# A graph layer's edge loop: paired first products, and a segment sum over 32-node windows in four column groups

**Profile.** One profiled execution on the slowest core, in us unless ns is written; L12 is line 12 of the kernel. 1 busy time (PEld: TensorE's weight loads), 2 busy tenths in 40 slices (PEclk: granted clock), 3 DMA queues, 4 the chain that ended last, 5 costly groups with the idle time before them and its releaser, 6 DMA issues.

```text
span 2059.2 us, 27377 instructions
## 1 busy us (share of the span) xinstructions
PE 1724.6 (84%) x7894; PEld 1135.5 (55%) x7894; DVE 690.8 (34%) x1389; ACT 313.0 (15%) x462; POOL 1530.9 (74%) x1619
## 2 busy tenths in 40 slices
PE   6887898788878898788888888889888888887986
PEld 4555565455555565455555555556555555554654
DVE  3533333333333333333333333343333333334432
ACT  1111111111111211111111111121111111112211
POOL 5777777777777777777777777777777777777774
PEclk7988878988889788988889888888888889889886
DMA  7232222223232332323223232233223223232321
GB/s 272 73 84 73 83 75 83 83 73 84 73 83 76 97 84 73 83 74 84 80 76 84 74 83 73 84 95 84 83 73 85 74 83 83 74 84 75 103 76 48
DMA packets 86200, 174.10 MB, mean 85 GB/s; under 512 B 42838, under 2 KB 43996, under 8 KB 86044
## 3 DMA queue, kind: packets, MB, share of 16 engines
q0 software_dynamic: 51584, 105.75, 20.3%
q1 hardware_dynamic: 33292, 64.73, 9.3%
q10 hardware_dynamic: 1296, 3.28, 0.4%
HBM read 167.21 MB, written 6.42 MB: 84 GB/s over the span
## 4 chain that ended last, share of the span: by engine, by line
POOL 57%; issue 22%; PE 16%; DVE 2%; POOLq 1%; DMA 1%; ACT 1%; DVEq 0%; ACTq 0%; SPq 0%
POOL hl_src L345 57%; PE w_ps L452 4%; PE agg_ps L473 4%; PE h_ps L461 4%; PE w_ps L450 1%; PE node_ps L514 1%; DVE stats L649 1%; DMA hl_src<-hl_table,idx_sb 1%; POOLq L354 0%; DVE hl_y L644 0%; ACT hl_y L407 0%; PE w_ps L439 0%; POOLq L357 0%; PE node_ps L452 0%; DVE msg_sb L622 0%
## 5 line engine op out<-in xcount | busy, mean ns | idle before, releaser
L345 POOL DMA_INDIRECT hl_src<-hl_table,idx_sb x1612 | 1525.0, 946 | 506.5 <-issue 489.5
L473 PE MATMUL agg_ps<-onehot,msg_sb 128*128 128x128 f32 x3224 | 538.6, 321 | 295.5 <-issue 237.9
L622 DVE TENSOR_TENSOR msg_sb<-w_ps,hl_src 128x512 f32<-128x512 f32 x403 | 278.5, 691 | 1190.5 <-DMA hl_src<-hl_table,idx_sb 1084.1
L473 PEld LDWEIGHTS agg_ps<-onehot,msg_sb 128*128 128x128 f32 x3224 | 485.7, 231 | 332.6 <-issue 315.7
L461 PE MATMUL h_ps<-rbf_sb,We_sb 64*128 64x512 f32 x806 | 535.8, 749 | 15.4 <-DVE split_rows L576 12.8
L452 PE MATMUL w_ps<-We_sb,h_sb 128*128 128x128 f32 x3224 | 547.3, 321 | 0.0
L390 ACT ACTIVATE h_sb<-h_ps,be_sb 128x512 f32<-128x512 f32 x403 | 276.9, 687 | 1658.2 <-PE h_ps L461 1658.1
L452 PEld LDWEIGHTS w_ps<-We_sb,h_sb 128*128 128x128 f32 x3224 | 461.5, 221 | 109.7 <-issue 109.7
L591 DVE TENSOR_TENSOR onehot<-const_ps,rel 128x512 f32<-128x512 f32 x403 | 274.4, 681 | 14.1 <-issue 13.9
L450 PEld LDWEIGHTS w_ps<-split_rows,ones 3*128 3x128 bf16 x403 | 37.3, 93 | 369.4 <-issue 369.4
L461 PEld LDWEIGHTS h_ps<-rbf_sb,We_sb 64*128 64x128 f32 x806 | 137.0, 212 | 74.6 <-issue 32.0
(11 more groups left out here) (52 smaller groups left out, 86.7 us busy)
## 6 DMA issues: line engine op xcount, KB each, us to landing
rbf_sb<-in_rbfT SPq DMA_DIRECT2D x101, 512.0 KB, 3.6
hl_src<-hl_table,idx_sb POOLq DMA_INDIRECT x1612, 2.5
xT_h2T<-in_xT SPq DMA_DIRECT2D x7, 448.0 KB, 6.0
x_sb<-in_x_rows SPq DMA_DIRECT2D x1, 3136.0 KB, 12.5
hl_table<-hl_y SPq DMA_DIRECT2D x12, 256.0 KB, 2.8
out<-hl_y ACTq DMA_DIRECT2D x4, 512.0 KB, 3.1
idx_sb<-in_srcT SPq DMA_DIRECT2D x101, 8.0 KB
dst_i<-in_dstT SPq DMA_DIRECT2D x1, 806.0 KB, 5.3
```

What stands on the lines that cost most here:

```text
L345: pool.indirect_dma_start(hl_src[:, out_slot, t * H:(t + 1) * H], None, hl_table[:, :], bass.IndirectOffsetOnAxis(ap=slot_tile, axis=0)).t ...
L473: last = pe.matmul(ps, msg_sb[:, place, t * H:(t + 1) * H], onehot[:, place, t * WIN:(t + 1) * WIN], start=(t == 0), stop=(t == TILES - 1))
L622: dve.tensor_tensor(msg_sb[:, place, :], w_ps[place][:, :], hl_src[:, j, :], ALU.mult).then_inc(msg_ready, 1)
```

**Old kernel.**

| | us |
|---|---|
| time, median of 3 (2061.09 to 2064.44) | 2062.13 |
| span of the profiled execution | 2059.2 |
| TensorE busy | 1724.6 (84%) |
| VectorE busy | 690.8 (34%) |
| ScalarE busy | 313.0 (15%) |
| GpSimd busy | 1530.9 (74%) |

**Task.**

```python
w   = silu(rbf @ We1 + be1) @ We2 + be2           # 206250 edges, 64 -> 128 -> 128
m   = w * (h[src] @ Wlin)                         # rows gathered by source node
agg = segment_sum(m, dst, num_segments=6250)      # dst is sorted
out = silu(agg @ Wn1 + bn1) @ Wn2 + bn2
x   = layernorm(h + (h + out))                    # eps 1e-05
```

**Patch.**

- The first products of two supertiles are issued one behind the other, on the two row halves of the array (64 rows each), into two PSUM banks.
- The window of a supertile is 32 nodes. Each tile's one-hot (32 columns) is the stationary side, and its product lands on 32 partitions of one bank, so that four tiles fill four column groups. ScalarE copies that bank to SBUF, and a product with a constant 0/1 matrix `fold` adds the four groups into a window of 32 nodes; it is issued one supertile later.
- The loop body is 12 supertiles and not 8; the ring of gathered rows has 6 slots and not 8; rbf and indices are loaded into three slots. The node parts lie elsewhere and have 3, 4, 3 and 3 groups; they use the banks of the first products, and the `x` rows are loaded into `hl_y` once the table is stored.
- The bias product has 128 rows (zeros but for three) instead of 3.

```diff
-BODY = 8
-WIN = 128
+BODY = 12
+SLOTS = 6
+WIN = 32
+WIDE = 128
...
-    for it in (LOOPS // 3, 2 * LOOPS // 3, LOOPS - 4):
-        passed = (it * BODY + SPLIT_AT) * NPAD // NSUP - WIN
+    for it in (LOOPS // 3, 2 * LOOPS // 3, LOOPS - 3):
+        passed = (it * BODY + SPLIT_AT) * NPAD // NSUP - WIDE
...
-        hl_src = sb("hl_src", [P, BODY, TILES * H], F32)
+        hl_src = sb("hl_src", [P, SLOTS, TILES * H], F32)
...
-        split_rows = sb("split_rows", [3, 2, ROWS * H], BF16)
-        ones3 = sb("ones3", [3, P], BF16)
+        split_rows = sb("split_rows", [P, 2, ROWS * H], BF16)
+        ones3 = sb("ones3", [P, P], BF16)
...
-        agg_ps = [bank("agg_ps0")[:, 0:WIN], bank("agg_ps1")[:, 0:WIN]]
-        node_ps = [bank("node_ps0"), bank("node_ps1")]
+        part_ps = bank("part_ps")[:, 0:WIDE]
+        agg_ps = bank("agg_ps")[:, 0:WIN]
+        node_ps = h1_ps
...
# SyncE
-            load_chunk(1, 1)
-            sp.dma_start(x_sb[:, :], x_rows).then_inc(x_loaded, 16)
+            for c in range(1, CHUNKS):
+                load_chunk(c, c)
+            sp.wait_ge(table_stored, 16 * NGRP)
+            sp.dma_start(hl_y[:, :], x_rows).then_inc(x_loaded, 16)
...
# GpSimd
-                if not at_first(it, j, BODY):
+                if not at_first(it, j, SLOTS):
                     pool.reg_add(rows_used, rows_used, 1)
                     pool.wait_ge(table_stored, 16 * NGRP)
                     pool.wait_ge(msg_ready, rows_used)
                 for t in range(TILES):
                     col = (j % CHUNK) * TILES + t
-                    gather(idx_sb[:, slot, col:col + 1], j, t, gathered[j])
+                    gather(idx_sb[:, slot, col:col + 1], j % SLOTS, t, gathered[j % SLOTS])
...
# ScalarE
             def step(it, j):
+                n = nth(it, j)
+                if to_come(it, j) > 2:
+                    silu(it, j + 2)
+                act.wait_ge(part_ready, n + 1)
+                if not at_first(it, j, 2):
+                    act.wait_ge(agg_ready, n - 1)
+                act.activation(part_sb[:, j % 2, :], part_ps, ACT.Copy).then_inc(part_copied, 1)
...
# TensorE
-            def first_product(it, j):
-                half = j % 2
-                if (j % CHUNK) == 0:
-                    pe.wait_ge(rbf_loaded[(j // CHUNK) % 2], turn(it, j, BODY) * 16)
-                if not at_first(it, j, 1):
+            def first_products(it, j, count):
+                q = j % BODY
+                if q % CHUNK == 0:
+                    pe.wait_ge(rbf_loaded[q // CHUNK], (it + j // BODY) * 16 + 16)
+                if not at_first(it, j, 2):
                     pe.wait_ge(silu_done, nth(it, j))
-                pe.matmul(h1_ps[:, :], We1_sb[half * K:(half + 1) * K, :], rbf_of(j),
-                          start=True, stop=True).then_inc(h1_ready, 1)
+                for i in range(count):
+                    pe.matmul(h1_ps[i][:, :], We1_sb[i * K:(i + 1) * K, :], rbf_of(q + i),
+                              start=True, stop=True).then_inc(h1_ready, 1)
...
-            def segment_sum(ps, place, done):
+            def window_parts(it, j):
+                n, place = nth(it, j), j % 2
+                pe.wait_ge(onehot_ready, n + 1)
+                pe.wait_ge(msg_ready, n + 1)
+                if not at_first(it, j, 1):
+                    pe.wait_ge(part_copied, n)
                 for t in range(TILES):
-                    last = pe.matmul(ps, msg_sb[:, place, t * H:(t + 1) * H],
-                                     onehot[:, place, t * WIN:(t + 1) * WIN], start=(t == 0), stop=(t == TILES - 1))
-                last.then_inc(done, 1)
+                    last = pe.matmul(part_ps[t * WIN:(t + 1) * WIN, :],
+                                     onehot[:, place, t * WIN:(t + 1) * WIN],
+                                     msg_sb[:, place, t * H:(t + 1) * H], start=True, stop=True)
+                last.then_inc(part_ready, 1)
+
+            def window_sum(n, place):
+                pe.wait_ge(part_copied, n + 1)
+                if not (isinstance(n, int) and n < 1):
+                    pe.wait_ge(added, n)
+                pe.matmul(agg_ps, part_sb[:, place, :], fold[:, :], start=True, stop=True)\
+                  .then_inc(agg_ready, 1)
...
             def step(it, j):
-                if to_come > 2:
-                    first_product(it, j + 2)
-                if to_come > 1:
+                left_over = to_come(it, j)
+                if j % 2 == 0 and left_over > 2:
+                    first_products(it, j + 2, min(2, left_over - 2))
+                if left_over > 1:
                     second_product(it, j + 1)
-                window_sum(it, j)
+                if not at_first(it, j, 1):
+                    window_sum(nth(it, j) - 1, 1 - j % 2)
+                elif j == 0:
+                    pe.wait_ge(fold_ready, 1)
+                window_parts(it, j)
...
# VectorE
-                make_onehot(place, rel[:, bass.ds(n * TILES, TILES)], onehot_ready)
+                make_onehot(onehot[:, place, :], WIN, rel[:, bass.ds(n * TILES, TILES)], onehot_ready)
...
                 cols = aggT[:, bass.ds(start, WIN)]
-                dve.tensor_tensor(cols, agg_ps[place], cols, ALU.add).then_inc(added, 1)
+                dve.tensor_tensor(cols, agg_ps, cols, ALU.add).then_inc(added, 1)
```

More of the change, by code:

```diff
@@ L54, in build_gnn_layer @@
     TAIL = NSUP - LOOPS * BODY
+    CHUNKS = BODY // CHUNK
     NGRP = -(-NBLK // ROWS)
     GROUPS = [(g * ROWS, min(NBLK, (g + 1) * ROWS)) for g in range(NGRP)]
-    AGG_COLS = NPAD - 1 + WIN
+    AGG_COLS = NPAD - 1 + WIDE
     FAR = float(1 << 20)
-    NWIN = -(-NPAD // WIN)
+    NWIN = -(-NPAD // WIDE)
     PARTS, done_groups = [], 0
-    for it in (LOOPS // 3, 2 * LOOPS // 3, LOOPS - 4):
-        passed = (it * BODY + SPLIT_AT) * NPAD // NSUP - WIN
+    for it in (LOOPS // 3, 2 * LOOPS // 3, LOOPS - 3):
+        passed = (it * BODY + SPLIT_AT) * NPAD // NSUP - WIDE
         groups = max(done_groups, passed // (ROWS * P))
@@ L69, in build_gnn_layer @@
     assert all(g1 > g0 for _, g0, g1 in PARTS) and done_groups < NGRP
-    assert K * 2 == P and LOOPS >= 2 and TAIL < CHUNK and BODY == 2 * CHUNK
+    assert K * 2 == P and LOOPS >= 2 and BODY == CHUNKS * CHUNK and BODY % SLOTS == 0
+    assert WIN * TILES == P and BODY % 2 == 0 and SLOTS % 2 == 0
     WEIGHT_LOADS = 7
+    H2T_GROUPS = max([g1 - g0 for _, g0, g1 in PARTS] + [LAST_PART[1] - LAST_PART[0]])
     hl_table = nc.dram_tensor("hl_table", (NPAD, H), F32, kind="Internal").ap()
@@ L82, in sem @@
             return ctx.enter_context(nc.semaphore(name))
-        xT_h2T = sb("xT_h2T", [P, NPAD], F32)
         hl_y = sb("hl_y", [P, NBLK * H], F32)
-        x_sb = sb("x_sb", [P, NBLK * H], F32)
         aggT = sb("aggT", [P, AGG_COLS], F32)
-        rbf_sb = sb("rbf_sb", [P, 2, 2 * SUP], F32)
-        idx_sb = sb("idx_sb", [P, 2, CHUNK * TILES], I32)
-        hl_src = sb("hl_src", [P, BODY, TILES * H], F32)
+        rbf_sb = sb("rbf_sb", [P, CHUNKS, 2 * SUP], F32)
+        idx_sb = sb("idx_sb", [P, CHUNKS, CHUNK * TILES], I32)
+        hl_src = sb("hl_src", [P, SLOTS, TILES * H], F32)
         h1_sb = sb("h1_sb", [P, 2, SUP], F32)
@@ L94, in build_gnn_layer @@
         onehot = sb("onehot", [P, 2, TILES * WIN], F32)
+        part_sb = sb("part_sb", [P, 2, H], F32)
+        h2T = sb("h2T", [P, H2T_GROUPS * ROWS * P], F32)
         dst_i = sb("dst_i", [P, NSUP * TILES], I32)
@@ L98, in build_gnn_layer @@
         missed = sb("missed", [P, NSUP * TILES], F32)
-        below = sb("below", [P, NSUP * TILES], F32)
+        below = h2T[:, 0:NSUP * TILES]
         counts = sb("counts", [P, 2 + len(PARTS)], F32)
@@ L116, in build_gnn_layer @@
         mix3 = sb("mix3", [3, 2, 2, H], F32)
-        split_rows = sb("split_rows", [3, 2, ROWS * H], BF16)
-        ones3 = sb("ones3", [3, P], BF16)
+        split_rows = sb("split_rows", [P, 2, ROWS * H], BF16)
+        ones3 = sb("ones3", [P, P], BF16)
         ones_col = sb("ones_col", [P, 1], F32)
-        iota_i = sb("iota_i", [P, WIN], I32)
+        iota_i = sb("iota_i", [P, WIDE], I32)
+        diff_i = sb("diff_i", [P, P], I32)
+        fold = sb("fold", [P, WIN], F32)
         stats = sb("stats", [P, NBLK, 6], F32)
@@ L125, in build_gnn_layer @@
         shift = sb("shift", [P, NBLK], F32)
+        with nc.sbuf_tensor("xT_sb", [P, NPAD], F32) as xT_in:
+            xT_sb = xT_in
         def bank(name):
             return ctx.enter_context(nc.psum_tensor(name, [P, 512], F32))
-        h1_ps = bank("h1_ps")
+        h1_ps = [bank("h1_ps0"), bank("h1_ps1")]
         w_ps = [bank("w_ps0"), bank("w_ps1")]
-        agg_ps = [bank("agg_ps0")[:, 0:WIN], bank("agg_ps1")[:, 0:WIN]]
-        node_ps = [bank("node_ps0"), bank("node_ps1")]
+        part_ps = bank("part_ps")[:, 0:WIDE]
+        agg_ps = bank("agg_ps")[:, 0:WIN]
         const_ps = bank("const_ps")
-        iota_ps = const_ps[:, 0:WIN]
-        count_ps = const_ps[:, WIN:WIN + 2]
```

(137 more changed lines are left out.)

2 lines of the change are left out of this document (removed).

**Effect.** Change in run time: +0.19%.

The changed kernel took 2066.28 us (median of 14 runs, 2064.87 to 2066.9) against 2061.83 us for the kernel before in the same comparison: a ratio of 1.0019, 95% interval 1.0011 to 1.0027. By the medians it is 4.5 us slower: a small change, of 0.2%, but the interval excludes 1. The profiled execution's span grew from 2059.2 to 2063.7 us.

What follows compares the result with a forecast made beforehand. The prediction took GpSimd's gathers to bound the edge loop, so only the tail would move: 2062.1 us plus 4.8 us for one more group of nodes, all exposed, gives 2067 us, range 2062 to 2071.5.

Steps and rivals of the forecast that it cites:

- the faster loop buys nothing: Edge loop: 1612 GpSimd gathers, 2015 us of the 2059.2 us span, stay; work taken from TensorE and VectorE was idle time.
- 6 slots are enough: Ring of gathered rows in the loop: VectorE about 14 us late at a node part, 22 us of slack remain, GpSimd shouldn't wait.
- What a group costs: Tail, last node part: one more group of 512 nodes costs 5.5 us, or 3.2 us at higher clock; 4.8 us taken, all exposed.
- the new chain behind the last message: Behind the message: parts, copy, fold and add were claimed to be worth under 1 us either way in the end.
- Slower and the same: Whole kernel's outcome: chance 0.50 for slower and 0.43 for the same, with 0.07 for faster.

**Why the prediction was right, and where its terms were off.**

**The main cause.** The kernel became 4.5 us slower because more work stands behind its edge loop, where nothing hides it: the node part there has 3 groups of 512 nodes and not 2 (the last of them a short one), 3.0 us, and a load of ScalarE's function table stands behind a wait, 1.3 us. The time from the last gather to the end grew from 21.07 to 25.25 us. With 2 groups there again the changed kernel was at 1.0004 of the kernel before (interval 0.9995 to 1.0013), and its tail 22.29 us; the kernel before with 3 groups, and nothing else changed, took 3.05 us more (1.0016, interval 1.0007 to 1.0025), and its tail 23.92 us. So one group is 2.9 us in the kernel before and 3.0 us in the changed one. With 2 groups and the table loaded early the changed kernel's tail is 21.02 us, as in the kernel before.

**That the faster loop buys nothing: right.** The prediction held that GpSimd's 1612 gathers, at 1.25 us each, set the loop, so that work taken from TensorE and VectorE would come out of idle time. GpSimd's row stayed the same (1525.0 and 1525.6 us busy, 946 ns each, 489.5 and 489.7 us of gap) while TensorE's busy time fell by 433 us. With one gather in four left, the kernel before took 1481 us and the changed one 1037 us: the change is worth 444 us where the gathers don't stand in front of it. The gain wasn't lost to a new wait; it lies under the gathers.

**That 6 slots are enough: right.** The prediction gave them 22 us of slack against a message 14 us late. The longest time that a node part kept VectorE from its messages was 20.2 us (1365.94 to 1386.10). GpSimd's waits for messages were 1.2 us in the whole run, none longer than its usual gap of 0.3 us, and 7.5 us of the slack were left in the worst place.

**What a group costs: the mis-sized term.** The prediction added up one more group from 2.06 us of first product, 2.6 us of second and 0.88 us of scaling, 5.5 us at the lower clock of TensorE or 3.2 us at the higher, as if all followed one another, and took 4.8. It is 2.9 to 3.0 us, and made of other parts. The largest, VectorE, had no term in that sum: the group's own sum and statistics (0.58 + 0.88 + 0.38 us and the gaps) made the stage behind the second product 1.9 us longer. Only one second product stands ahead of VectorE's work, whatever the number of groups, and it became 1.0 to 1.1 us shorter: with 3 groups behind the loop it took 1.3 to 1.5 us at a granted clock of 1.00, with 2 groups 2.3 to 2.6 us at 0.50. Ahead of it TensorE had been on the first products for 4.2 us in the kernel before and 3.4 us in the changed one with 3 groups, without a break, and for 2.5 us in both with 2; the clock rose in the 3-group tails alone. The stage of the first products is 1.7 us longer in the kernel before, and 0.7 us in the changed one, where a table load covers a part of it. Scaling and store add 1.1 us. The way from the last window add to the first product differs too (0.74 us shorter with 3 groups in the kernel before, 0.27 us longer in the changed one); nothing shows that as the group's doing.

**What stands between product and silu: the step that was missed.** The prediction allowed the new chain behind the last message (parts, copy, fold, add) under 1 us either way, which the chain itself kept to: from the last gather to the last window add it is 0.4 us shorter (5.18 to 4.79). The prediction had no term for the table load of ScalarE. Its 1.28 us used to run at 2031.11, 17 us ahead of need; in the changed kernel it runs at 2049.05, behind the wait, when the first product is already there. ScalarE's new copies don't keep it from loading earlier, as it is idle for 6.63 us ahead of the load. With a scratch silu ahead of the waits (and 2 groups) the way from the first product to the second fell from 4.43 to 3.15 us, and the tail from 22.29 to 21.02 us; in the measured times the two runs' intervals overlap (1.0004 and 0.9996 of the kernel before), so that the 1.3 us rests on the traces. The Trainium skill states about the same for the load alone: "ScalarE: Activation LUTs", section "What ACT_TABLE_LOAD costs", has some 1283 ns, and the trace agrees with 1.28 us.

So the predicted 2067 us came within 1 us of 2066.28 partly by luck, by two errors that cancel: a group too dear by nearly 2 us, and a table load of 1.3 us left out. That the loop would gain nothing, and that the added group behind it would cost most of what is lost, was no luck. Slower and the same had nearly even chances in the prediction (0.50 and 0.43), and a change of 0.2% is that close.

**Open.** From the last window add to the first product of the tail the five tails take 2.2 to 3.7 us. Of that 0.6 to 2.3 us stand last on TensorE without a wait that the profile shows (1.35 us in the kernel before, 2.21 us in the changed one). Up to 0.75 us of the loss lies there; what it is was not tried. Nor was it tried what moved the table load behind the wait; the changed kernel has one wait more (`o2_ready`) ahead of that silu. The second product is 0.2 to 0.3 us shorter in the changed kernel at either clock (1.30 and 2.33 us, where it was 1.48 and 2.62), and which part of the change does that is not shown. The last gather of the changed kernel ends 0.3 us later in its trace, which was not followed.

**What to carry to other kernels.**

- Before an engine is made faster, look at the row of the engine that issues the transfers: a constant time for each and a constant gap behind it, with hardly another wait, is a floor that no work on the other engines moves, and its busy share (74% here) needn't be the highest on the page.
- Constants of the tiling, such as a loop body of 12 and not 8, and the place of the last node part set how much work is left behind the loop; there each group shows in the time (2.9 to 3.0 us here), and can be tuned apart from the loop.
- Look where a table load stands: ahead of the wait of the instruction that needs it, it can be hidden; behind that wait it shows in full (1.28 us here), though the engine sat idle for 6.63 us ahead of it.

**What the runs showed of the hardware.**

- Two first products on the two row halves take together what one takes alone: at the higher clock 1.13 us for both, and 1.12 us for one. The Trainium skill's "TensorE: Matmul & The Clock Gate", section "Part 3: Packing small matmuls — row/col tiling", has matmuls on separate tiles of the array run concurrently; the trace agrees for the two row halves. The four tiles of a segment sum on four column groups took 0.43 us, with 0.31 us for the fold behind them, and 1.06 us one after another on all 128 columns of the array.
- With less to do, TensorE's mean granted clock fell from 0.846 to 0.773; with the gathers cut, when it was busy 91 to 96% of the span, it was 0.964 to 0.971. A part of the work saved was thus given back as slower work, which cost nothing in the loop, where the gathers set the time.
